# Filter steps two turns apart, rings of three for the logarithms, and a wait of every second block's gathers in a product stage

## The diff under test

The first odd block whose filter is made in the stage is 9, not 7, so one more filter is made ahead of it and one fewer in it (167 for 168). `a1` and `a2` become rings of three, and the waits ahead of ACT's `soft1` and `soft2` ask for the buffer of three filters before, not of the one before. `soft1` stands in ACT's step of the even block ahead of the basis of two filters later; `soft2` stands in the step of the odd block. `z1` runs one filter ahead of the block and `z2` one behind. `larger1` goes ahead of `products` in the even block, for the filter one back, and `finish` comes three back. POOL waits, ahead of the gathers of an even block b, for `z2` of filter b/2 - 5. The loads of distances and edge attributes are put at even blocks, and the loop over blocks is unrolled for twelve blocks at its start, not six.

```diff
@@ -49,7 +49,7 @@
 KT = -(-EPP // P)
 KR = EPP - (KT - 1) * P
 KL = E - (P - 1) * EPP
-ODD0 = 7
+ODD0 = 9
 C_ALL = 342
 MADE_IN_C = [b for b in range(NB) if b % 2 == 0 or b < ODD0 or b > C_ALL]
 FC = len(MADE_IN_C)
@@ -1203,7 +1203,8 @@
             rows_e = sbt("rows_e", [P, U, C4, D])
             dist = sbt("dist4", [P, R, BLK])
             ef4 = sbt("ef4", [P, R, BLK])
-            s1, a1, a2, gt = (sbt(n, [P, BLK]) for n in ("s14", "a14", "a24", "gt4"))
+            s1, gt = sbt("s14", [P, BLK]), sbt("gt4", [P, BLK])
+            a1, a2 = sbt("a14", [P, R, BLK]), sbt("a24", [P, R, BLK])
             fa, fb, fixed = sbt("fa", [P, D]), sbt("fb", [P, D]), sbt("fixed", [P, D])
             fa_t, fb_t, ct = sbt("fa_t", [P, P]), sbt("fb_t", [P, P]), sbt("ct", [P, P + 1])
             ps1, ps2 = banks[0:R], banks[R:2 * R]
@@ -1286,9 +1287,9 @@
                 return Filt((b.c - n) // 2, b.reg)
 
             def all_blocks(engine, body, last=NB + 2):
-                for r in range(U):
-                    body(Edge(r), "both")
-                with engine.Fori(1, FIRST_ALL - 2) as i:
+                for b in range(2 * U):
+                    body(Edge(b), "both")
+                with engine.Fori(2, FIRST_ALL - 2) as i:
                     for r in range(U):
                         body(Edge(r, i), "both")
                 for b in range(U * (FIRST_ALL - 2), U * (FIRST_ALL + 1)):
@@ -1344,10 +1345,10 @@
                     for b in range(NB + 2):
                         load(Edge(b + U))
                         store_run(Edge(b - 2))
-                        if b % 2:
-                            load_dist(filter_at(Edge(b), 1).plus(R))
-                        elif b >= U:
-                            load_ef(filter_at(Edge(b), 0))
+                        if b % 2 == 0:
+                            load_dist(Filt(b // 2 + R))
+                            if b >= 2 * (R + 1):
+                                load_ef(Filt(b // 2 - 1))
                     for r in range(U):
                         sp.wait_ge(s_rst[r], 16 * (1 + (NB - r + U - 1) // U))
 
@@ -1357,6 +1358,8 @@
                         r = b % U
                         if b >= U:
                             pool.wait_ge(s_v, b + 1)
+                        if b % 2 == 0 and 0 <= b // 2 - 5 < ND:
+                            pool.wait_ge(s_z24, b // 2 - 3)
                         for c in range(C4):
                             pool.indirect_dma_start(out=hgat[:, r, c, :], out_offset=None, in_=x1_d,
                                                     in_offset=bass.IndirectOffsetOnAxis(ap=edge_src[:, b, c:c + 1], axis=0)
@@ -1394,38 +1397,42 @@
                     def soft1(f):
                         if f.exists():
                             act.wait_ge(s_z14, f.value(1, 1))
-                            act.wait_ge(s_s14, f.value(1, R))
-                            nc.scalar.activation(a1[:], ps1[f.third()][:], ACT.Relu, bias=c1_turned[:], scale=-1.0
+                            act.wait_ge(s_s14, f.value(1, 1))
+                            l = a1[:, f.third()]
+                            nc.scalar.activation(l, ps1[f.third()][:], ACT.Relu, bias=c1_turned[:], scale=-1.0
                                                  ).then_inc(s_r1, 1)
                             act.wait_ge(s_r1, f.value(1, 1))
-                            nc.scalar.activation(a1[:], a1[:], ACT.Exp, bias=soft_max[:], scale=-1.0).then_inc(s_e14, 1)
+                            nc.scalar.activation(l, l, ACT.Exp, bias=soft_max[:], scale=-1.0).then_inc(s_e14, 1)
                             act.wait_ge(s_e14, f.value(1, 1))
-                            nc.scalar.activation(a1[:], a1[:], ACT.Ln, bias=halves[:], scale=0.5).then_inc(s_l14, 1)
+                            nc.scalar.activation(l, l, ACT.Ln, bias=halves[:], scale=0.5).then_inc(s_l14, 1)
 
                     def soft2(f):
                         if f.exists():
                             act.wait_ge(s_z24, f.value(1, 2))
-                            act.wait_ge(s_g4, f.value(1, R))
-                            nc.scalar.activation(a2[:], ps2[f.third()][:], ACT.Relu, bias=soft_max[:], scale=-1.0
+                            act.wait_ge(s_g4, f.value(1, 1))
+                            l = a2[:, f.third()]
+                            nc.scalar.activation(l, ps2[f.third()][:], ACT.Relu, bias=soft_max[:], scale=-1.0
                                                  ).then_inc(s_r2, 1)
                             act.wait_ge(s_r2, f.value(1, 1))
-                            nc.scalar.activation(a2[:], a2[:], ACT.Exp, bias=soft_max[:], scale=-1.0).then_inc(s_e24, 1)
+                            nc.scalar.activation(l, l, ACT.Exp, bias=soft_max[:], scale=-1.0).then_inc(s_e24, 1)
                             act.wait_ge(s_e24, f.value(1, 1))
-                            nc.scalar.activation(a2[:], a2[:], ACT.Ln, bias=halves[:], scale=0.5).then_inc(s_l24, 1)
+                            nc.scalar.activation(l, l, ACT.Ln, bias=halves[:], scale=0.5).then_inc(s_l24, 1)
 
                     nc.scalar.preload_act_table_set("natural_log_exp_and_others")
                     for r in range(U):
                         act.sem_inc(s_rst[r], 16)
                     copy_masks(Edge(0))
+                    basis_of(Filt(0))
+                    basis_of(Filt(1))
 
                     def body(b, stage):
                         if b.c % R == 1:
                             copy_masks(b.plus(2))
                         if stage == "both" and b.c % 2 == 0:
-                            basis_of(filter_at(b, 0))
+                            soft1(filter_at(b, 0))
+                            basis_of(filter_at(b, 0).plus(2))
                         if stage == "both" and b.c % 2:
-                            soft2(filter_at(b, 3))
-                            soft1(filter_at(b, 1))
+                            soft2(filter_at(b, 1).plus(-2))
 
                     all_blocks(act, body)
 
@@ -1450,11 +1457,12 @@
 
                     pe.sem_inc(s_z24, 1)
                     pe.wait_ge(s_one, 1)
+                    z1(Filt(0))
 
                     def body(b, stage):
                         if b.c % 2 == 0:
-                            z1(filter_at(b, 0))
-                            z2(filter_at(b, 2))
+                            z1(filter_at(b, 0).plus(1))
+                            z2(filter_at(b, 0).plus(-1))
 
                     all_blocks(pe, body, 0)
                     pe.wait_ge(s_fab, 2)
@@ -1471,7 +1479,7 @@
                             if b.c % 2 and stage == "both" and (b.reg is not None or ODD0 <= b.c < C_ALL):
                                 dve.wait_ge(s_fin, filter_at(b, ODD0).value(1, 2))
                             elif b.c % 2 and (b.reg is not None or b.c > C_ALL):
-                                dve.wait_ge(s_fi[r], b.nth(16, 16 * (2 - FIRST_ALL)))
+                                dve.wait_ge(s_fi[r], b.nth(16, 16 * (len(range(r, ODD0, U)) + 1 - FIRST_ALL)))
                             else:
                                 dve.wait_ge(s_fi[r], b.nth())
                             dve.wait_ge(s_gt[r], b.nth(16 * C4, 16 * C4))
@@ -1500,14 +1508,14 @@
                         if f.exists():
                             dve.wait_ge(s_l14, f.value(1, 1))
                             dve.wait_ge(s_z24, f.value(1, 1))
-                            nc.vector.scalar_tensor_tensor(s1[:], ps1[f.third()][:], c1_less[:], a1[:], ALU.add, ALU.max
+                            nc.vector.scalar_tensor_tensor(s1[:], ps1[f.third()][:], c1_less[:], a1[:, f.third()], ALU.add, ALU.max
                                                            ).then_inc(s_s14, 1)
 
                     def finish(f):
                         if f.exists():
                             dve.wait_ge(s_l24, f.value(1, 1))
                             dve.wait_ge(s_fin, f.value(1, 1))
-                            nc.vector.scalar_tensor_tensor(gt[:], ps2[f.third()][:], -LN2, a2[:], ALU.add, ALU.max
+                            nc.vector.scalar_tensor_tensor(gt[:], ps2[f.third()][:], -LN2, a2[:, f.third()], ALU.add, ALU.max
                                                            ).then_inc(s_g4, 1)
                             dve.wait_ge(s_g4, f.value(1, R + 1))
                             dve.wait_ge(s_ei[f.third()], f.nth())
@@ -1524,12 +1532,12 @@
                     products(Edge(0), "both")
 
                     def body(b, stage):
+                        if stage == "both" and b.c % 2 == 0:
+                            larger1(filter_at(b, 0).plus(-1))
                         products(b.plus(1), stage)
-                        if stage == "both" and b.c % 2 == 0:
-                            larger1(filter_at(b, 2))
                         run_on(b)
                         if stage == "both" and b.c % 2:
-                            finish(filter_at(b, 5))
+                            finish(filter_at(b, 1).plus(-R))
 
```

## What the kernel has to compute

```
x = layernorm(x + three graph convolutions of x)          # stages ahead of the change
bf  = exp(coeff * (dist - centers)**2)                    # 200,000 edges x 128: the basis
bf  = ssp(bf @ W1 + b1)                                   # ssp(x) = softplus(x) - ln 2: larger1
bf  = ssp(bf @ W2 + b2)                                   # the filter: finish
msg = x[src] * edge_attr * bf * cut                       # x[src]: the gathers
agg = segment_prod(msg, dst)                              # dst is sorted: running products
out = layernorm(x + ssp(agg @ W3 + b3))
```

## Baseline

| what | value |
|---|---|
| median of three runs | 5292.31 us (5288.58 to 5295.34) |
| the profiled execution's own time | 5288.28 us |
| its span | 5286.5 us |
| PE busy | 3712.9 us (70%) |
| DVE busy | 3547.3 us (67%) |
| ACT busy | 2398.5 us (45%) |
| POOL busy | 1913.1 us (36%) |
| granted TensorE clock, mean | 0.749 |
| from 2875 to 4895 us (2020 us): PE, DVE, ACT, POOL busy | 1019.03, 1407.57, 909.49, 1304.96 us |
| granted clock in that stretch | 0.51 |

### One profiled run, no edit

One profiled execution on the slowest core, in us unless ns is written; L12 is line 12 of the kernel. 1 busy time (PEld: TensorE's weight loads), 2 busy tenths in 40 slices (PEclk: granted clock), 3 DMA queues, 4 the chain that ended last, 5 costly groups with the idle time before them and its releaser, 6 DMA issues. The chain is left out here.

```text
span 5286.5 us, 67666 instructions
## 1 busy us (share of the span) xinstructions
PE 3712.9 (70%) x20550; PEld 2078.6 (39%) x20550; DVE 3547.3 (67%) x6351; ACT 2398.5 (45%) x3984; POOL 1913.1 (36%) x1883
## 2 busy tenths in 40 slices
PE   4888886999999999999999355555555555555203
PEld 3777774455555555545554122222222222222102
DVE  7999996555555555555552667777777777777766
ACT  3666664454444445544440344444444444444203
POOL 5222003000100000100001676666666666666775
PEclk9888887999999999999999555555555555555555
DMA  3333334788888888888886554445555555555552
GB/s 115 135 133 129 127 129 154 225 267 264 260 264 265 267 260 265 267 273 269 270 267 188 163 161 153 153 153 153 153 154 154 154 155 154 153 153 155 163 155 84
DMA packets 679504, 993.32 MB, mean 188 GB/s; under 512 B 71922, under 2 KB 425063, under 8 KB 679351
## 3 DMA queue, kind: packets, MB, share of 16 engines
q1 hardware_dynamic: 588647, 856.58, 51.2%
q0 software_dynamic: 59936, 119.71, 7.6%
q10 hardware_dynamic: 30768, 15.26, 1.0%
HBM read 711.72 MB, written 279.55 MB: 188 GB/s over the span
## 5 line engine op out<-in xcount | busy, mean ns | idle before, releaser
L1361 POOL DMA_INDIRECT hgat<-x_rows,edge_src x1564 | 1511.1, 966 | 761.0 <-issue 417.7
L952 PE MATMUL bank<-gran,hp 128*128 128x490 bf16 x7056 | 1530.8, 373 | 36.3 <-DVE hp L1086 36.3
L1438 PE MATMUL bank<-dist,v_sb 128*128 128x512 f32 x336 | 348.5, 1141 | 1004.8 <-ACT dist L1392 1004.8
L952 PEld LDWEIGHTS bank<-gran,hp 128*128 128x128 bf16 x7056 | 679.1, 96 | 805.8 <-DVE hp L1086 38.6
L805 POOL DMA_INDIRECT x_sb<-h_rows,last_i x147 | 143.5, 976 | 1833.5 <-DMA h_rows<-h_out 1762.2
L594 PE MATMUL bank<-hi_hot,lo_hot 128*128 128x49 bf16 x7840 | 573.4, 219 | 93.9 <-DVE hi_hot L430 91.4
L594 PEld LDWEIGHTS bank<-hi_hot,lo_hot 128*128 128x128 bf16 x7840 | 545.2, 155 | 217.0 <-issue 68.9
L1409 ACT ACTIVATE a<-bank,soft_max 128x512 f32<-128x512 f32 x168 | 115.4, 687 | 1063.9 <-DVE gt L1510 935.0
L1493 DVE TENSOR_SCALAR factor<-rows_e,m_same,m_first 128x128 f32<-128x128 f32 x1564 | 567.3, 363 | 42.6
L535 ACT CAST stage<-bank 128x490 bf16<-128x490 f32 x784 | 451.3, 576 | 304.4 <-PE bank L594 296.6
L1013 DVE TENSOR_SCALAR t<-bank,c_sb 128x512 f32<-128x512 f32 x223 | 167.2, 750 | 596.6 <-PE bank L927 596.6
(11 more groups left out here) (229 smaller groups left out, 4669.1 us busy)
## 6 DMA issues: line engine op xcount, KB each, us to landing
gran<-step_counts SPq DMA_DIRECT2D x336, 857.5 KB, 4.9
dist<-weight_by_step SPq DMA_DIRECT2D x391, 256.0 KB, 4.1
running_products<-rows_e SPq DMA_DIRECT2D x391, 256.0 KB, 3.5
step_counts<-stage SPq DMA_DIRECT2D x112, 857.5 KB, 3.6
edge_filter_times_attr<-g_out SPq DMA_DIRECT2D x223, 256.0 KB, 4.7
efl<-edge_filter_times_attr SPq DMA_DIRECT2D x223, 256.0 KB, 4.0
ef<-in_edge_attr SPq DMA_DIRECT2D x223, 224.0 KB
ef<-in_edge_attr SPq DMA_DIRECT2D x168, 256.0 KB, 2.9
```

The lines of the kernel that those rows point to most:

```text
L952: last = nc.tensor.matmul(y, hp[:, 7 * g + i, part, :], gran[:, g, :, i * IS:(i + 1) * IS], start=first, stop=last_)
L1361: pool.indirect_dma_start(out=hgat[:, r, c, :], out_offset=None, in_=x1_d, in_offset=bass.IndirectOffsetOnAxis(ap=edge_src[:, b, c:c + 1], ...
L1438: nc.tensor.matmul(ps1[f.third()][:], v1_sb[:], dist[:, f.third()], start=True, stop=True).then_inc(s_z14, 1)
```

## On the chip

New time over old: 0.9547, so faster.

| | before | after |
|---|---|---|
| median, 8 runs each | 5291.84 us | 5051.16 us |
| range | 5288.58 to 5295.35 us | 5049.33 to 5061.72 us |
| ratio, 95% interval | | 0.9547 [0.9536, 0.9557] |
| span of the profiled execution | 5286.5 us | 5048.9 us |
| first gather starts, last one ends | 2924.2, 5183.0 us | 2924.9, 4944.5 us |

The kernel is 240.7 us faster. The two last lines say where: the gathers' stretch shrank from 2258.8 to 2019.6 us, by 239.2 us, and the spans differ by 237.6 us. What lies ahead of it, with the filter that moved there, grew by 0.7 us, and what lies behind took 103.5 us before and 104.4 us after.

What follows compares the result with a forecast made beforehand. The prediction took GpSimd's gathers to bound the product stage once the ring of waits was cut: 5292 us before, less 273 us for unheld gathers, plus 10 us of costs, gives about 5030 us, between 4995 and 5095.

Steps and rivals of the forecast that it cites:

- the limit that the stage would run into: Product stage: GpSimd, whose eight gathers at 1.27 us each take 10.2 us of a two-block turn.
- A ring of waits through the single buffer sets the turn: Product stage: `finish` frees `a2` for `soft2`, then `soft1`, `larger1` and VectorE's work; claimed to set the 11.9 us turn.
- With three buffers and the steps two turns apart: Product stage: ScalarE's softplus need no longer fit between `finish` and `larger1`, removing a wait of 2.84 us a turn.
- VectorE could go at 9.1 us a turn, but GpSimd can't follow: Product stage: VectorE works about 9.1 us of a turn, but eight gathers take 10.2 us, so GpSimd binds.
- The unheld gathers: Gathers' stretch: 1564 gathers at 1.27 us, the pace where nothing held them, take 1986 us, 273 us less than 2259.
- The filter moved, filling and waits cost some 10 us: Filter moved to the earlier stage, filling of longer rings and added waits on GpSimd: some 10 us more, by estimate.
- GpSimd's new wait would not bind: Ahead of even blocks' gathers: `z2` of eight blocks back is done several blocks before GpSimd comes to it; not binding.
- The way to a slower kernel: Held gathers start only after the turn's `z2`, ending each turn about 2 us later, 167 times: 5630 us; slower, chance 0.05.
- the sum of 5292 - 273 + 10: Whole kernel: time before, less the gain from unheld gathers, plus the added costs, about 5030 us.

## Looking back

### Why the prediction was right

The forecast was 5030 us with a range of 4995 to 5095; the kernel took 5051.16 us, 0.9547 [0.9536, 0.9557] of the time before. Right were the direction, the limit that the stage would run into, and the size within 21 us.

**The main cause.** In the kernel before, no engine was full in the product stage; a turn of two blocks took 11.9 us because two rings of waits, 11.87 us and about 11.7 us long, closed in `soft2` on ScalarE. In the first, VectorE's `finish` frees the one buffer that `soft2` writes, `soft2` and `soft1` must end before VectorE's `larger1`, and VectorE's own work leads from there to the next `finish`. In the second, ScalarE's basis comes after `soft1`, TensorE's first matmul waits for the basis, the second matmul stands behind it, and `soft2` waits for that. The change cuts both, and the turn falls to 10.4 us, the time of eight gathers on GpSimd: the stretch of the gathers went from 2258.8 to 2019.6 us, which is all of the gain. On the kernel before, three buffers for the logarithms alone gave 25 us, TensorE's two steps in the other order alone gave nothing (ratio 1.0006 [0.9997, 1.0016]), and both together took 5072.01 us. That is shown; which of the moved steps in the change does how much was not taken apart further.

**Point by point.**

- "A ring of waits through the single buffer sets the turn": half right. It does hold the turn by itself, but a second ring 0.15 us shorter stood beside it, and the prediction did not look for one. Had the change been the three buffers alone, the same argument would have forecast some 230 us too much (5030 us, where that kernel took 5266.31 us). That the change moved the steps which cut the second ring as well was luck for this step of the forecast.
- "With three buffers and the steps two turns apart" the ring is cut: the order does it, the buffers do not. With the new order and single buffers the kernel took 5049.65 us, the same as with three. In that run `soft2` still waits 4.6 us a turn for the buffer and nobody waits for `soft2`.
- "VectorE could go at 9.1 us a turn, but GpSimd can't follow": right, and tested. With a quarter of the gathers taken off GpSimd, and plain transfers on SyncE's queue in their place, the turn fell to 9.0 us and the kernel to 4735.14 us.
- The unheld gathers, put at 1564 x 1.27 = 1986 us: the mis-sized term. They took 2019.6 us, 34 us more, since the mean gather took 987 ns over the whole stage, where the sum had taken the 967 ns of blocks without filters: 1564 x 0.020 = 31 us, and the other 3 us are the rounding of 1.272 to 1.27.
- "The filter moved, filling and waits cost some 10 us": too much, as far as the profile shows: the work ahead of the stage grew by 0.7 us and that behind it by 0.9 us. That GpSimd's new wait would not bind was right: the `z2` it asks for ended 23.7 us or more before GpSimd came to it. Without that wait the kernel took 5044.64 us, with a ratio (0.9531 [0.9515, 0.9547]) whose interval overlaps with that of the change, so a smaller cost of another kind stays open.
- The way to a slower kernel, gathers held back by the second matmul, did not come about: the profile puts the idle time before 22 of 1564 gathers down to that matmul, 0.30 us each, which is no more than the gap between any two gathers.

The two sizes together make up the miss: 34 us of gain too much and 8 us of cost too much turn the sum of 5292 - 273 + 10 = 5029 us into 5055 us, for 5051 measured; most of the last 4 us is that the medians differ by 240.7 us and the profiled executions by 237.6 us.

### What to carry to other kernels

A wait for two things is put down to the one that came last, and the trace says nothing of the one that came 0.15 us earlier; before a ring is cut, follow every input of the waiting step back, and see how much the turn may shrink until the next one holds. Where steps can be moved so that each has most of a turn of slack, try that before more buffers: here the order alone was worth as much as order and buffers together. The floor is then the engine whose gaps are only its own issue time, and its pace in a stretch where nothing holds it gives the new time: 1986 us for 2019.6 us here, a little low, because the mean gather took 987 ns in the whole stage and 967 ns in that stretch.

### What the runs showed of the hardware

Gathers of one size did not take one time, and their mean, from 3600 to 4400 us, depended on the kernel around them: 960 ns where GpSimd was held by VectorE, 991 ns in the changed kernel, 1010 ns with the two edits on the old order, with a median of 944 to 947 ns in all of them. Counted in the traces from 3600 to 4200 us, 5% of the gathers took over 1.0 us before, 21% after the change and 29% with the two edits. What VectorE was doing when a gather began tells the long ones from the others. In the whole trace of the changed kernel 305 gathers took over 1.0 us, and 303 of them began while VectorE was in a multiplication with both inputs in SBUF: 125 in `products`, 150 in that of `run_on` (`rows_e`), 28 in that of `finish` (`efl`). Of the 652 that began while VectorE was idle or in one of the two operations that read a bank of TensorE's results (`larger1` and the first of `finish`), none did. The size follows the moment: gathers that began with some 0.6 us of `products` still to run took 1420 ns on average (38 of them), with 0.3 us 1114 ns (37), with under 0.15 us 945 ns (21). One of the long ones, behind the `products` that started at 4016.00 us, in the timeline of the changed kernel:

```profile
4014.98 0.94 POOL L1364 DMA_INDIRECT hgat<-x_rows,edge_src  x1 [0.30 <-issue]
...
4016.00 0.69 DVE L1487 TENSOR_TENSOR prod_e<-hgat,efl 128x512 f32<-128x512 f32 x1 [1.95 <-issue]
...
4016.23 1.28 POOL L1364 DMA_INDIRECT hgat<-x_rows,edge_src  x1 [0.30 <-issue]
...
4017.82 0.99 POOL L1364 DMA_INDIRECT hgat<-x_rows,edge_src  x1 [0.30 <-issue]
```

The Trainium skill, page "SBUF — State Buffer", section "Who interferes with whom", says that a VectorE instruction with two inputs in SBUF contends with a GpSimd instruction that reads SBUF, and that the order of issue decides which of them is blocked. The trace agrees where the gather is the later one, by the numbers above. The other way round it shows no such wait: a `products` that began 0.1 to 0.9 us behind the start of a gather took its usual 692 ns on average, 694 at most (179 of them). No run here varied the overlap by itself, so the page's reason is not shown; that a gather which begins during such an operation is the longer the more of the operation is left is what the trace shows.

A gather's row on GpSimd is about 0.94 us long and its data land 2.8 us (median) after the issue, so the row is not the transfer, and yet it is the row with its 0.30 us gap that set the pace. The Trainium skill, page "Perfetto Trace Analysis", section "What “DMA-bound” means", lists such a case among those of a DMA-bound kernel: the track of the issuing engine's sequencer is solid with slices which are the making of descriptors, not the moving of data. The trace agrees that the track is solid: in the changed kernel the gaps between gathers are 469.3 us in 1540 times, 0.30 us each, and with plain transfers on another queue in place of a quarter of the gathers the kernel was 316 us faster. That the row is the making of descriptors is the page's word and not shown here.
